# Four consecutive tokens on each partition, in place of tokens 128 apart

## The edit

Group g of x is rows 512g to 512g+511 of the core's input. Partition p held its tokens p, 128+p, 256+p and 384+p; it now holds tokens 4p to 4p+3, which are 2 KB in a row in DRAM. The output, 512 tokens, is laid out in the same way; each of its two stores takes two of the four tokens of every partition. The rest of the kernel works on the tokens in this order.

```diff
             def load_x(g):
-                sp.dma_start(x[:, g * GT:(g + 1) * GT, :], io["x"][:, g * GT:(g + 1) * GT, :]).then_inc(x_in[g], 16)
+                sp.dma_start(x[:, g * GT:(g + 1) * GT, :], io["x"][:, g, :, :]).then_inc(x_in[g], 16)
...
-    io["x"] = io["x"].rearrange("(n p) d -> p n d", p=P)
-    io["out"] = out.rearrange("(n p) d -> p n d", p=P)
+    io["x"] = io["x"].rearrange("(g p j) d -> p g j d", p=P, j=GT)
+    io["out"] = out.rearrange("(p j) d -> p j d", j=GT)
```

## The program it belongs to

```python
x = L0_attn_query                       # (2, 2048, 128)
xn = _layernorm(x, axis=-1)
x = x + _L0_attn_ref(xn, ...) + _L0_ffn_ref(xn, ...)

# attention
q = _split_heads(query @ q_w.T + q_b, h) / scale      # 16 heads of 8
k = _split_heads(query @ k_w.T + k_b, h)
v = _split_heads(query @ v_w.T + v_b, h)
attn = softmax(einsum('bhqd,bhkd->bhqk', q, k))
out = (attn @ v, heads joined) @ out_w.T + out_b

# experts, token by token
scores = softmax(hidden_states @ gate_w.T + gate_b); top_v, top_i = top_k(scores, 2)
for e in range(8):
    gate = (top_i == e).sum(-1) * top_v.sum(-1)
    h = relu(hidden_states @ wi.T + bi + (hidden_states @ lora_A[e].T) @ lora_B[e].T)
    out = out + gate * (h @ wo.T + bo)
```

## The kernel as it stood

| | before |
|---|---|
| time, median of 3 runs | 226.44 us (226.42 to 226.48) |
| profiled execution: its own time | 226.11 us |
| profiled execution: span of the slowest core, of all cores | 224.3 us, 221.4 to 224.3 us |
| mean granted TensorE clock of the cores | 0.969 to 0.985 |
| PE busy | 202.9 us (90%) |
| DVE busy | 179.3 us (80%) |
| ACT busy | 163.1 us (73%) |
| POOL busy | 53.1 us (24%) |
| DMA packets, all queues | 14073, 11.77 MB |

### Its profile

The page is one execution under the profiler, slowest core; times in us unless marked ns, Lnnn a source line. Parts: engine busy times, 40 slices in busy tenths (PEclk is TensorE's granted clock), DMA queues, the critical chain, the costliest instruction groups (busy, mean ns, idle before and its releaser), DMA issues.

```text
span 224.3 us, 3804 instructions; the slowest of 8 cores (221.4 to 224.3 us)
## 1 busy us (share of the span) xinstructions
PE 202.9 (90%) x1274; PEld 69.7 (31%) x1274; DVE 179.3 (80%) x244; ACT 163.1 (73%) x337; POOL 53.1 (24%) x137
## 2 busy tenths in 40 slices
PE   7595979998799999999999999999999999978774
PEld 7443643354122233223223222322232233212123
DVE  3669789979899989998998999899989989920103
ACT  3145453325889888897988898888979888988960
POOL 1567130364511111221111111112211111111000
PEclk9859699999999999999999999999999999999996
DMA  5931538930030312214030000000000000000001
GB/s 139 189 109 41 158 96 255 279 99 0 7 95 19 101 54 54 76 35 106 1 109 1 1 6 0 1 3 1 1 4 3 0 1 3 1 0 4 1 0 47
DMA packets 14073, 11.77 MB, mean 52 GB/s; under 512 B 2342, under 2 KB 13830, under 8 KB 14054
## 3 DMA queue, kind: packets, MB, share of 16 engines
q1 hardware_dynamic: 13030, 11.42, 19.1%
q0 software_dynamic: 1024, 0.11, 0.4%
HBM read 7.02 MB, written 4.19 MB: 50 GB/s over the span
## 4 chain that ended last, share of the span: by engine, by line
PE 75%; DVE 7%; ACT 7%; DMA 4%; issue 4%; SPq 1%; ACTq 0%; DVEq 0%
PE psO L893 28%; PE psE L875 22%; PE psM L801 12%; DMA x<-in_x 4%; PE psE L823 3%; ACT probs L701 3%; PE psE L845 3%; DVE pmax L544 3%; DVE xn L466 2%; PE psO L852 1%; PE psM L744 1%; ACT x L690 1%; PE psO L845 1%; PE psE L753 1%; DVE rest L475 1%
## 5 line engine op out<-in xcount | busy, mean ns | idle before, releaser
L544 DVE TENSOR_REDUCE pmax<-psM 128x1 f32<-128x1024 f32 x128 | 150.5, 1218 | 10.9 <-PE psM L801 9.9
L701 ACT ACTIVATE probs<-psE 128x512 f32<-128x512 f32 x244 | 127.4, 603 | 14.0 <-PE psE L875 11.5
L893 PE MATMUL psO<-probs,v_aug 128*30 128x512 f32 x512 | 68.1, 603 | 6.3 <-ACT probs L701 3.5
L875 PE MATMUL psE<-qM,kM 51*128 51x512 bf16 x244 | 71.6, 382 | 1.7 <-ACT probs L701 0.5
L801 PE MATMUL psM<-kM,qM 48*128 48x512 bf16 x256 | 62.3, 383 | 2.2 <-DVE pmax L544 2.2
L875 PEld LDWEIGHTS psE<-qM,kM 51*128 51x128 bf16 x244 | 17.8, 94 | 64.3 <-ACT probs L701 56.0
L419 POOL DMA_DIRECT2D qM<-m_rows x32 | 18.0, 564 | 58.9 <-ACT m_rows L680 57.0
L801 PEld LDWEIGHTS psM<-kM,qM 48*128 48x128 bf16 x256 | 14.3, 93 | 24.7 <-DVE pmax L544 17.6
L893 PEld LDWEIGHTS psO<-probs,v_aug 128*30 128x30 f32 x512 | 10.1, 106 | 23.4 <-issue 13.5
L402 POOL CAST m_parts<-rowmax 128x4 bf16<-128x4 f32 x16 | 3.0, 186 | 58.5 <-DVE rowmax L550 58.5
L665 ACT ACTIVATE hs<-psE,w_ffn 128x512 f32<-128x512 f32 x6 | 4.0, 686 | 8.2 <-PE psE L845 5.5
(11 more groups left out here) (109 smaller groups left out, 155.4 us busy)
## 6 DMA issues: line engine op xcount, KB each, us to landing
kM<-k_slots SPq DMA_DIRECT2D x32, 96.0 KB, 2.7
qM<-q_slots SPq DMA_DIRECT2D x16, 96.0 KB, 2.7
k_slots<-parts SPq DMA_DIRECT2D x4, 336.0 KB, 3.5
x<-in_x SPq DMA_DIRECT2D x4, 256.0 KB, 6.3
k_slots<-parts SPq DMA_DIRECT2D x4, 224.0 KB, 3.4
w_ffn<-in_w_ffn SPq DMA_DIRECT2D x1, 834.0 KB, 12.2
qM<-m_rows POOLq DMA_DIRECT2D x32, 3.0 KB, 1.7
k_slots<-parts SPq DMA_DIRECT2D x4, 112.0 KB, 3.8
```

The costliest lines, as they stand in the source:

```text
L544: dve.tensor_reduce(pmax[:, h % 2, qt, c:c + 1], psM[:, slot_of["max", m], :, :], AX.XY, ALU.max).then_inc(m_done, 1)
L701: act.activation(probs[:, n % NPB, :], ring(("scores", n)), ACT.Exp).then_inc(exp_done, 1)
L875: pe.matmul(ring(("scores", n)), kM[rows, h, s * P:(s + 1) * P], qM[rows, h, :], start=True, stop=True).then_inc(scores_ready, 1)
L893: mm = pe.matmul(psO[32 * g:32 * g + VROWS, :], v_aug[:, key_tile(s, n % 2), h // 2, w0:w0 + VROWS], probs[:, n % NPB, :], start=first, st ...
```

## Timing with the edit

The kernel now needs 1.1% less time.

| | before | with the change |
|---|---|---|
| time, median | 226.46 us (226.42 to 227.04, 4 runs) | 224.49 us (223.75 to 224.66, 4 runs) |
| ratio to before, 95% interval | | 0.9888 (0.9851 to 0.9925) |
| span of the slowest core, profiled execution | 224.3 us (core 7) | 222.7 us (core 0) |
| mean span of the 8 cores, profiled execution | 222.8 us | 221.1 us |
| DMA packets of SyncE's queue | 13030 | 11238 |

The kernel is 1.1% faster. Some executions of any kernel here are some per cent slower than the rest; the ratios leave those out, the medians of time do not, so the two need not agree exactly. The first rows are the page of the kernel with the change; its 1792 packets fewer are 4 loads x 384 and 2 stores x 128, and the bytes are the same.

The account below looks back on a forecast made before the run. In the first 13 us VectorE waits for x, with the DMA engines nearly full. 226.4 - 2.0 (waits) - 0.2 (stores) gave about 224.2 us, put at 224.1 us for the clock; range 222.6 to 226.1 us.

Parts of the forecast that it names:

- The waits that can go: First 13 us: VectorE idles 4.0 us for groups 1, 2 and 3 of x; half, 2.0 us, was estimated to go.
- That group 1's statistics would end just as the deviation of group 0 is ready: Front, VectorE: group 1's statistics, 1.3 us, would just end at group 0's rstd, 6.75 us; so not all 4.0 us go.
- Packets, not bytes, seem to cost: Loads of x: DMA engines 0.95 and 0.87 busy at only 224 and 123 GB/s, so 128 rows replace 512 per group.
- the side remark that x would win against the weights: Loads of x: with 2 KB rows x should also get a larger share against the weights in flight; no separate size.
- The clock: Front, TensorE: earlier group 1 shortens the pause where the clock fell to 0.83, then 0.50; likeliest 224.1 us, not 224.2.
- The stores: End of kernel: two output stores, 1.9 us each to land, go from 512 B to 1 KB rows; 0.2 us off the last.

## Afterwards

### Why the prediction was right, and which of its steps were not

It said 224.1 us, 2.3 us less than before, because the 2 KB loads take waits out of the first 13 us; measured were 224.49 us. The main cause is as forecast: x lands sooner, by some 0.7 us at group 1 from the longer rows themselves, and behind it because the weights no longer hold up groups 2 and 3. With the loads alone changed the kernel took 224.40 us against 226.97 us (ratio 0.9927, 0.9885 to 0.9968), and the statistics of the last group of x started at 9.96 us in the mean of the cores against 12.41 us in the same comparison with x loaded as before.

**The waits that can go.** The prediction counted 2.0 us, half of VectorE's idle time ahead of groups 1, 2 and 3 of x. On the slowest core 3.35 us went: group 3's statistics start at 9.59 us in place of 12.94 us. The term was too small for that core and about right in the mean of the cores, where it was 1.7 us. That group 1's statistics would end just as the deviation of group 0 is ready came true on that core, where a wait of 0.19 us for it is left, but not on most: with the change six of the eight cores still wait 1.4 to 2.1 us for group 1, and its landing is the last thing that holds the front up there. In the mean of the cores the wait for group 1 fell from 2.14 to 1.43 us and that for group 3 from 0.67 us to nothing.

**"Packets, not bytes, seem to cost".** This step was right for one part of the gain and wrong for the other, where the side remark that x would win against the weights was the main thing. The part of the packets is group 1. In the means of the 8 cores its statistics start at 6.3 to 6.8 us with rows of 2 KB, at 7.0 to 7.3 us with 512 B and at 7.9 us with 256 B. With 512 B they start as late when the weights behind x are held back until x has landed (7.04 us) as when they are not (7.08 us). So some 0.7 us come with the longer rows, whatever is behind them; 0.1 us of that is that SyncE issues the load at 1.64 in place of 1.76 us. Whether the rest is a cost of each packet or a larger share against the two small packs of weights between the groups is not told apart. The part of the weights is the waits for groups 2 and 3. From group 1's statistics to group 3's the mean was 4.35 and 5.33 us in two executions with 512 B and free weights, and 3.40 us, which is what the work between them takes, with the weights held back and not one packet less; with 2 KB rows and free weights it was 3.61 and 3.47 us. The change won 0.7 to 1.9 us there. Cutting the rows to 256 B did not make the kernel slower (226.07 us against 226.97 us), since SyncE then needed 3.00 us in place of 0.98 us to issue two groups and so issued the FFN weights 4 us later: group 1 came later, and the waits behind it were gone.

The Trainium skill, DMA: Bandwidth & Descriptors, section "Why small descriptors are slow (HBM only)", gives a fixed overhead of about 3 cycles per packet beside one cycle for 32 bytes. By it a row of 512 B would take 19 cycles and four of them 76, one of 2 KB 67, an estimate of 12% off the engine time of x. The packet records here have a median of 27 ns for 512 B and 84 ns for 2 KB, 22% less for the same bytes; but the means are 31 and 130 ns (slowest core of each profile), and the share of the 16 engines' time that SyncE's queue took is 19.1% before and 19.2% with the change. So a saving of engine time in all is not shown. The same page of the Trainium skill, in "Queues, rings and completion order", says that each engine takes its descriptors in order but that a later one can finish its write before an earlier one, and that completion is not first in, first out. The bytes agree on completion: 2128 KB had moved when group 3 landed before, of only 1285 KB issued up to and with it. Whether an engine ever changed the order is not shown. Most of the overtaking was on engines that were ahead: from 8 to 12.5 us mostly one or two of the 16 still had packets of x. Why free weights slow those down was not followed.

**What was missing from the sum: a give-back in the first head.** The prediction let the front's gain pass unchanged through the rest. On the slowest core 1.0 us of it was lost between the first row maximum and the end of the first head's (10.60 us in place of 9.60 us), where TensorE now waited 0.94 us for the keys to come back from DRAM. Their loads stood behind 672 KB of stores that nothing needs before head 2. With those stores issued behind the loads, all 8 cores took 9.60 us, and the kernel 224.21 us (227.89 us for the kernel before in that comparison); it is one profiled execution, so that the stores are the cause is likely and not shown. Where this wait is longer it costs far more than itself. In a run with the loads alone changed, one core waited 1.67 us, its granted clock then fell from 1.00 to 0.50, and its first head took 14.47 us; that execution took 227.3 us.

**The clock.** The prediction gave 0.1 us for a shorter pause of TensorE, in which the clock had fallen to 0.50. That pause did vanish on the slowest core: the granted clock between 7.2 and 13 us was 1.00 in place of 0.83 and 0.50. What it gave is not told apart from zero: from the statistics of group 3 to the first row maximum the slowest core took 19.20 us, against 19.29 us, though 2.9 us of the first low stretch lay in there before. A second stretch of about 3.4 us at 0.50 comes behind the next pause of TensorE in both, and it moved forward with the front. Before (core 7) and with the change (core 0), with the busy time of TensorE as the second number and the clock as the third from the end:

```profile
20.00:22.00 2.00, 0.49 (x3) 0.37 (x4) 2.00 (x5) 1.18 (x3) 1.37 (x2) 1.00 0.28 62
22.00:24.00 2.00, 2.00 (x5) 0.85 (x5) 1.93 (x10) 0.81 (x2) 0.00 (x0) 0.67 0.33 74
```

```profile
16.00:18.00 2.00, 0.41 (x2) 0.20 (x2) 2.00 (x6) 1.18 (x3) 1.92 (x4) 0.98 0.30 57
18.00:20.00 2.00, 1.84 (x4) 1.10 (x5) 2.00 (x10) 0.81 (x2) 0.02 (x1) 0.50 0.28 60
```

This second stretch does cost: with the change the three cores with a clock of 0.50 behind 17 us take 19.20 to 20.41 us from group 3's statistics to the first row maximum, the other five 18.04 to 18.67 us. The tail, too, varies from the same instructions: 6.92 us on the slowest core before, 7.76 us with the change, 7.25 and 7.01 us in the mean of the cores. On the slowest core with the change the clock was 0.50 from 216 us on, before it fell only after 220 us.

**The stores.** 0.2 us were counted for output rows of 1 KB. The median landing fell from 1.9 to 1.7 us, but with the stores alone changed the ratio was 0.9976 (0.9946 to 1.0007), so no gain is shown.

So on the slowest core the total came out near 2 us by luck, through errors that cancel: 1.3 us too little for the front, against 1.0 us in the first head and 0.8 us in the tail that were not foreseen.

There is one thing more that the sum over one core could not see. The time is that of the slowest of 8 cores. Over all executions of one comparison the mean of all cores fell from 223.2 to 221.7 us with the loads alone changed, 1.5 us, and the mean of the slowest from 225.2 to 223.3 us, 1.9 us: the late group 3 hit some cores harder than others (10.4 to 12.9 us before, 9.5 to 10.5 us with the change), and less of that spread is a gain by itself.

### What to carry to other kernels

Look at what is issued behind a load that something waits for: if more bytes have moved by its landing than were issued up to it, what came later has overtaken it, and longer rows, or a later issue of what competes, can get that back. Then find the transfer whose landing is the last to hold up the point that you measure: here it was group 3's on the slowest core before, and group 1's on most cores with the change. A gain at the front reaches the end only if the next transfer on the way comes sooner as well; look for stores that nobody needs yet standing ahead of it in the same queue. With several cores, read each stretch on all of them, since the slowest one before and after need not be slow for the same reason.

### What the hardware showed that was not expected

- A transfer with many rows holds up the engine that issues it. Two loads of x took SyncE 0.91 us to issue with 128 rows each, 0.98 us with 512 and 2.1 to 3.0 us with 1024, and the next load, of the row weights, 0.43, 0.5 to 1.6 and 1.5 to 2.5 us.
- Holding the weights back made the last group of x land sooner (9.12 us against 12.37 us in the mean of the cores of the run of the same comparison with x loaded as before) and the kernel no faster: 228.55 us against 226.97 us, ratio 1.0027 (0.9987 to 1.0066), with the first head over 9.75 us on six of eight cores. Why the keys came later there was not followed further.
- An idle stretch of TensorE of 1.67 us in the middle of busy work was followed by about 7 us at a granted clock of 0.50 on one core (0.50 from 34 to 38 us, 0.65 in the mean from 38 to 42 us); on another core 0.94 us was not, with the clock at 1.00 all through the windows from 30 to 42 us.
